# Attention probabilities transposed by VectorE and DRAM in place of TensorE, attention and output one iteration later

**Profile.** The page is one execution under the profiler, slowest core; times in us unless marked ns, Lnnn a source line. Parts: engine busy times, 40 slices in busy tenths (PEclk is TensorE's granted clock), DMA queues, the critical chain, the costliest instruction groups (busy, mean ns, idle before and its releaser), DMA issues.

```text
span 934.0 us, 17541 instructions
## 1 busy us (share of the span) xinstructions
PE 909.1 (97%) x5328; PEld 801.4 (86%) x5328; DVE 608.6 (65%) x1283; ACT 442.9 (47%) x1213; POOL 406.4 (44%) x369
## 2 busy tenths in 40 slices
PE   7799999999999999999999999999999999999788
PEld 5689889898989889898988989898898989898666
DVE  5867575666657566665756666575756666575985
ACT  4556263644636254453626355362636446362542
POOL 1245362634436263543635354453626344362550
PEclk9799999999999999999999999999999999999989
DMA  9450412323050322305041231404123230401102
GB/s 250 77 91 8 69 27 45 51 35 61 0 79 17 49 47 45 51 2 87 6 64 32 45 51 20 70 6 68 27 45 51 34 61 0 80 15 51 62 12 79
DMA packets 278398, 45.94 MB, mean 49 GB/s; under 512 B 269424, under 2 KB 273520, under 8 KB 278384
## 3 DMA queue, kind: packets, MB, share of 16 engines
q1 hardware_dynamic: 278384, 45.77, 26.8%
HBM read 43.65 MB, written 2.10 MB: 49 GB/s over the span
## 4 chain that ended last, share of the span: by engine, by line
PE 90%; DVE 5%; ACT 2%; issue 1%; SPq 1%; DMA 0%; DVEq 0%; ACTq 0%
PE bank L651 74%; PE bank L680 6%; PE bank L681 6%; PE bank L642 3%; DVE acc L1071 1%; SPq L303 1%; DVE acc L1113 0%; DVE weight_f L868 0%; SPq L321 0%; DVE stats L936 0%; DMA raw<-in_L_xattn_w_v 0%; ACT qkT L472 0%; DVE rows L970 0%; DVE qkT L861 0%; DVE xT L861 0%
## 5 line engine op out<-in xcount | busy, mean ns | idle before, releaser
L651 PE MATMUL bank<-ctxT,wkT 128*128 128x512 f32 x768 | 188.2, 394 | 0.0
L651 PE MATMUL bank<-wvT,ctxT 128*128 128x256 f32 x1536 | 187.2, 283 | 0.8 <-POOL wvT L405 0.8
L651 PEld LDWEIGHTS bank<-wvT,ctxT 128*128 128x128 f32 x1536 | 185.5, 192 | 1.2 <-POOL wvT L405 1.2
L651 PE MATMUL bank<-woT,attnT 128*128 128x512 f32 x768 | 178.5, 390 | 2.9 <-POOL attnT L411 2.9
L651 PE MATMUL bank<-xT,wqT 128*128 128x512 f32 x768 | 181.1, 392 | 0.0
L651 PEld LDWEIGHTS bank<-woT,attnT 128*128 128x128 f32 x768 | 143.0, 188 | 32.2 <-issue 2.4
L651 PEld LDWEIGHTS bank<-xT,wqT 128*128 128x128 f32 x768 | 144.1, 189 | 29.4
L651 PEld LDWEIGHTS bank<-ctxT,wkT 128*128 128x128 f32 x768 | 141.7, 188 | 28.4
L861 DVE TENSOR_TENSOR qkT<-bank,qkT 128x512 fp32r<-128x512 f32 x128 | 85.6, 689 | 114.9 <-ACT qkT L472 113.5
L511 ACT ACTIVATE scores_area<-scores_area,neg_max 128x128 f32<-128x128 f32 x256 | 99.9, 391 | 63.1 <-DVE neg_max L890 63.1
L922 DVE TENSOR_TENSOR acc<-bank,acc 128x512 f32<-128x512 f32 x120 | 82.4, 687 | 64.9 <-PE bank L651 64.9
(11 more groups left out here) (74 smaller groups left out, 1257.4 us busy)
## 6 DMA issues: line engine op xcount, KB each, us to landing
raw<-in_L_xattn_w_k SPq DMA_DIRECT2D x64, 128.0 KB, 3.0
raw<-in_L_xattn_w_v SPq DMA_DIRECT2D x64, 128.0 KB, 3.0
raw<-in_L_xattn_w_q SPq DMA_DIRECT2D x64, 128.0 KB, 3.1
raw<-in_L_xattn_w_out SPq DMA_DIRECT2D x128, 64.0 KB, 2.3
acc<-in_x SPq DMA_DIRECT2D x4, 512.0 KB, 5.4
pos<-in_L_xattn_position_bias SPq DMA_DIRECT2D x16, 128.0 KB, 2.1
out<-raw SPq DMA_DIRECT2D x8, 256.0 KB, 2.0
scores_area<-in_ctx SPq DMA_DIRECT2D x4, 256.0 KB, 3.1
```

Source lines behind the costliest of these rows:

```text
L651: last = nc.tensor.matmul(bank, stationary[s], moving[t], start=(m == 0), stop=(m == n - 1))
```

**Starting point.**

- time, median of 3: 936.88 us (lowest 935.39, highest 1286.22)
- the profiled execution, span: 934.0 us
- PE busy: 909.1 us (97%)
- PEld / DVE / ACT / POOL busy: 801.4 / 608.6 / 442.9 / 406.4 us
- 441 to 495 us (about one iteration), PE / DVE / ACT / POOL busy: 54.00 / 34.47 / 25.59 / 24.39 us
- pos transfers of two iterations issued at: 445.81 and 499.49 us
- granted TensorE clock, 441 to 495 us: 1.00
- chain that ended last: PE 90%, DVE 5%, ACT 2%

**Computes.**

```python
def _L0_xattn_ref(hidden_states, key_value_states, attention_mask, position_bias, ln_weight, w_q, w_k, w_v, w_out):
    x = _rmsnorm(hidden_states, ln_weight)
    h_q = (x @ w_q.T).reshape(b, lq, H, DH)
    h_k = (key_value_states @ w_k.T).reshape(b, lk, H, DH)
    h_v = (key_value_states @ w_v.T).reshape(b, lk, H, DH)
    score = jnp.einsum('bqhd,bkhd->bhqk', h_q, h_k) + position_bias[None]
    score = jax.nn.softmax(jnp.where(m, score, -jnp.inf), axis=-1)
    score = jnp.where(m, score, 0.0)
    attn = jnp.einsum('bhqk,bkhd->bqhd', score, h_v).reshape(b, lq, H * DH)
    return hidden_states + attn @ w_out.T
...
x = x + jnp.tanh(g_xattn[0]) * _L0_xattn_ref(_layernorm(x), ctx_4096, mask, ...)
x = x + jnp.tanh(g_ffn[0]) * (_layernorm(x) @ (weight * weight_scale).T + bias)
```

**Modification.** The PT steps leave TensorE. VectorE transposes the normalized probabilities within 32x32 blocks in SBUF. ScalarE's queue stores them to DRAM (256 KB for each half of a head) and loads them back with the blocks at their transposed places, in rows of 32 floats (128 bytes), four transfers of 64 KB for each half. ScalarE then copies the high part, and GpSimd subtracts for the low part. Attention A of a pair's heads and its output O move to the next iteration; the loop has 14 iterations, the prologue takes Q, K and S of both heads of the first pair, the epilogue two pairs' attention. The TensorE step list of the loop is new, and so are the orders of the other engines. Core of the diff:

```diff
-    SECOND_HEAD = [("K", 1, 0), ("Q", 1, 0), ("Q", 1, 1), ("PT", 0, 0), ("PT", 0, 1), ("K", 1, 1)]
-    BODY = (SECOND_HEAD + quarters("A", 0) + quarters("S", 1)
-            + [("Q", 0, 0), ("Q", 0, 1), ("K", 0, 0), ("PT", 1, 0), ("K", 0, 1), ("PT", 1, 1)]
-            + [("A", 1, 0), ("A", 1, 1), ("S", 0, 0), ("S", 0, 1), ("A", 1, 2), ("A", 1, 3),
-               ("S", 0, 2), ("S", 0, 3)]
-            + [("V", j) for j in range(B // 2)] + [("O", b) for b in range(B)])
+    PROJECTIONS = ([("Q", 0, 0), ("Q", 0, 1), ("K", 0, 0), ("K", 0, 1)] + quarters("A", 0) + quarters("S", 0)
+                   + [("Q", 1, 0), ("Q", 1, 1)] + quarters("A", 1) + [("K", 1, 0), ("K", 1, 1)]
+                   + quarters("S", 1) + [("V", j) for j in range(B // 2)])
+    BODY = PROJECTIONS + [("O", b) for b in range(B)]
...
+    blocked_probs = nc.dram_tensor("blocked_probs", [2, 2, P, 512], F32, kind="Internal").ap()
...
         @block.gpsimd
             with pool.Fori(0, LOOPS) as i:
...
+                weight_lo(body_units, ("TQ", 0, 2), i)
+                weight_lo(body_units, ("TK", 0, 2), i)
+                add_bias_and_mask(0, 16 * i + 48, body.done(("S", 1, 3), i))
+                transposed_probs_lo(2 * i + 2, 0)
+                transposed_probs_lo(2 * i + 2, 1)
+                normalize_probs(2 * i + 3)
+                weight_lo(body_units, ("TV", 0, 2), i)
+                weight_lo(body_units, ("TV", 1, 2), i)
...
         @block.scalar
+            def transposed_probs_hi(head, half, last_read):
+                whole, hi, _ = pT_halves(half)
+                if last_read is not None:
+                    act.wait_ge(bank_full, last_read)
+                act.wait_ge(pT_landed[half], 64 * head + 64)
+                nc.scalar.activation(hi, whole, ACT.Copy).then_inc(pT_hi_ready, 1)
+
+            def store_blocks(head, s):
+                for half in range(2):
+                    act.wait_ge(probs_blocked, 2 * head + half + 1)
+                    nc.scalar.dma_start(blocked_probs[s, half], blocked[:, half, :]).then_inc(blocks_stored[half], 16)
+
+            def load_blocks(head, s):
+                for half in range(2):
+                    act.wait_ge(blocks_stored[half], 16 * head + 16)
+                    for j in range(4):
+                        nc.scalar.dma_start(
+                            pT_f32[32 * j:32 * (j + 1), half, :].rearrange("p (b i q) -> p b i q", i=4, q=32),
+                            blocked_probs[s, half].rearrange("(i p) (b j q) -> j p b i q", p=32, j=4, q=32)[j]
+                        ).then_inc(pT_landed[half], 16)
...
             with act.Fori(0, LOOPS) as i:
...
+                for j in range(B // 2):
+                    attention_hi(body, ("A", 1, j), i)
+                split_hi(body, ("K", 1, 1), i)
+                weight_hi(body_units, ("TQ", 0, 2), body.done(("Q", 1, 1), i), i)
+                weight_hi(body_units, ("TK", 0, 2), body.done(("K", 1, 1), i), i)
+                store_blocks(2 * i + 2, 0)
+                exps(2 * i + 3, [0])
+                split_hi(body, ("V", 0), i)
+                load_blocks(2 * i + 2, 0)
+                exps(2 * i + 3, [1])
+                split_hi(body, ("V", 1), i)
+                for half in range(2):
+                    transposed_probs_hi(2 * i + 2, half, body.done(("A", 1, 2 * half + 1), i))
+                split_hi(body, ("V", 2), i)
+                split_hi(body, ("V", 3), i)
+                weight_hi(body_units, ("TV", 0, 2), body.done(("V", 3), i), i)
+                weight_hi(body_units, ("TV", 1, 2), body.done(("V", 3), i), i)
+                store_blocks(2 * i + 3, 1)
...
         @block.tensor
             with pe.Fori(0, LOOPS) as i:
                 pe.wait_ge(w_ready, body_units.first_step + i * len(BODY_UNITS))
+                for half in range(2):
+                    project(body, ("Q", 0, half), i)
...
         @block.vector
+            def block_probs(head, half, first=False):
+                dve.wait_ge(probs_ready, 2 * head + half + 1)
+                if not first:
+                    dve.wait_ge(blocks_stored[half], 16 * head)
+                    dve.wait_ge(pT_ready, 2 * head + half - 1)
+                nc.vector.transpose(blocked[:, half, :].rearrange("p (b n) -> p b n", b=HB),
+                                    probs[:, half * HB:(half + 1) * HB, :]).then_inc(probs_blocked, 1)
...
             with dve.Fori(0, LOOPS) as i:
...
+                split_lo(body, ("K", 1, 1), i)
+                transpose_weights(body_units, ("TQ", 0, 2), 64 * i + 192, i)
+                add_half, maximum = score_steps(body, 1, i, 2 * i + 3)
+                for half in range(2):
+                    add_half(half)
+                    maximum(half)
+                transpose_weights(body_units, ("TK", 0, 2), 64 * i + 192, i)
+                split_lo(body, ("V", 0), i)
+                invert_sums(2 * i + 3, 0)
+                split_lo(body, ("V", 1), i)
+                invert_sums(2 * i + 3, 1)
+                block_probs(2 * i + 3, 0)
+                split_lo(body, ("V", 2), i)
+                block_probs(2 * i + 3, 1)
+                split_lo(body, ("V", 3), i)
+                transpose_weights(body_units, ("TV", 0, 2), 64 * i + 192, i)
+                transpose_weights(body_units, ("TV", 1, 2), 64 * i + 192, i)
                 for b in range(B):
                     accumulate(body, ("O", b), i)
```

More of the change, by code:

```diff
@@ L63, in fillable @@
     def fillable(self, step, *operands, i=0):
-        n = max([self.index[step] - BANKS + 1] + [self.index[s] + 1 for s in operands])
-        return self.first_step + n + i * len(self.steps)
+        n = self.index[step]
+        back = 8 if n >= 8 else 4 if n < 4 else 12
+        n = max([n - back + 1] + [self.index[s] + 1 for s in operands])
+        return max(self.first_step + n, 0) + i * len(self.steps)
 def flamingo_layer(nc, x, ctx_rows, mask, g_xattn, g_ffn, pos_bias, ln_weight, w_q, w_k, w_v, w_out,
@@ new lines, in flamingo_layer @@
+    PROLOGUE_UNITS = [("TK", 0, 0), ("TV", 0, 0), ("TV", 1, 0), ("TQ", 0, 0), ("TK", 1, 0), ("TQ", 1, 0),
+                      ("TQ", 0, 1), ("TK", 0, 1), ("TV", 0, 1), ("TV", 1, 1)]
+    BODY_UNITS = [("TO", 0, 0), ("TO", 1, 0), ("TQ", 1, 1), ("TK", 1, 1),
+                  ("TQ", 0, 2), ("TK", 0, 2), ("TV", 0, 2), ("TV", 1, 2)]
+    EPILOGUE_UNITS = [("TO", 0, 0), ("TO", 1, 0), ("TQ", 1, 1), ("TK", 1, 1), ("TP", 0, 1), ("TP", 1, 1)]
+    assert len(PROLOGUE) % BANKS == 4 and len(BODY) % BANKS == 4
@@ L149, in flamingo_layer @@
         attnT = halves("attnT", [P, 2, B * P])
+        last_attnT = qkT
+        woT_of_last = tuple(t.rearrange("p c n -> p (c n)").rearrange("p (s d) -> p s d", s=2) for t in wvT)
         wfT = tuple(t[:, :, 0:D] for t in xT)
@@ L157, in flamingo_layer @@
         rows = sb("rows", [P, 2, D], F32)
+        blocked = rows
+        pT_f32 = sb("pT_f32", [P, 2, 512], F32)
         ident = sb("ident", [P, P], F32)
@@ L233, in flamingo_layer @@
         probs_ready = sem("probs_ready")
+        probs_blocked = sem("probs_blocked")
+        blocks_stored = [sem(f"blocks_stored{h}") for h in range(2)]
+        pT_landed = [sem(f"pT_landed{h}") for h in range(2)]
+        pT_hi_ready = sem("pT_hi_ready")
+        pT_ready = sem("pT_ready")
         sums_safe = sem("sums_safe")
@@ L290, in blocks, with attn_slot, pT_halves @@
             return bank[:, :, 0, :], bank[:, :, 1, :]
-        def attn_slot(s, j):
-            return [t[:, s, 2 * j * P:(2 * j + 2) * P].rearrange("p (b n) -> p b n", b=2) for t in attnT]
+        def attn_slot(step):
+            kind, s, j = step
+            return [t[:, s, 2 * j * P:(2 * j + 2) * P].rearrange("p (b n) -> p b n", b=2)
+                    for t in (last_attnT if kind == "LA" else attnT)]
+        def pT_halves(half):
+            return [pT_f32[:, half, :].rearrange("p (b n) -> p b n", b=HB)] + [
+                t[:, half * HB:(half + 1) * HB, :] for t in pT]
         block = stack.enter_context(nc.Block())
@@ L405, in weight_lo, with attention_lo, transposed_probs_lo @@
                 nc.gpsimd.tensor_tensor(lo, flat, hi.bitcast(F32), ALU.subtract).then_inc(w_ready, 1)
[L407 to L414, removed]
+            def attention_lo(step, head):
+                hi, lo = attn_slot(step)
+                j = step[2]
+                pool.wait_ge(attn_hi_ready, 4 * head + j + 1)
+                nc.gpsimd.tensor_tensor(lo, attn_sum[:, j, :, :], hi.bitcast(F32),
+                                        ALU.subtract).then_inc(attn_ready, 1)
+            def transposed_probs_lo(head, half):
+                whole, hi, lo = pT_halves(half)
+                pool.wait_ge(pT_hi_ready, 2 * head + half + 1)
+                nc.gpsimd.tensor_tensor(lo, whole, hi.bitcast(F32), ALU.subtract).then_inc(pT_ready, 1)
+            for unit in (("TK", 0, 0), ("TV", 0, 0), ("TV", 1, 0), ("TQ", 0, 0)):
                 weight_lo(pro_units, unit)
@@ L439, in _ @@
```

(219 more changed lines are left out.)

462 lines of the change are left out of this document (179 added, 283 removed), and 4 rows, old and new, of the table EPILOGUE.

**Effect.** Change in run time: +9.2%.

The changed kernel takes 1023.06 us (1020.19 to 1024.31, 4 runs), the kernel before 936.96 us in the same comparison: 1.092 times as long, 95% interval 1.091 to 1.094. That is 86 us more, 13 us beyond the 1010 us that were predicted and inside the range. One execution of the kernel before took 1286.22 us in a slower state and is left out of the ratio.

The account below looks back on a forecast made before the run. TensorE was taken to bound the kernel before; after the change it waits on a chain through the other engines. 936.9 + 66 (loop) + 8 (first iteration) gave about 1010 us, between 955 and 1045.

Parts of the forecast that it names:

- TensorE bounds the kernel before, and its transposes are on the path: TensorE's PT steps: 256 transposes taken out, 64 times 0.44 = 28 us, all on the path that sets the end.
- VectorE and ScalarE lose nothing, GpSimd gains four subtractions of 1.3 us an iteration: Other engines' work: block transposes replace VectorE's PT subtractions, ScalarE's copies stay, GpSimd gains four subtractions of 1.3 us an iteration.
- Eight loads and two stores keep ScalarE about 4.9 us: ScalarE's queue, per head: issuing eight loads and two stores takes about 4.9 us in which it does no copy.
- The chain takes 28 to 30 us against 22.5 us of V and O, so TensorE waits 5 to 7 us for the value weights: Second head's scores to next projection: chain of 28 to 30 us, only about 22.5 us of matmuls; TensorE waits 5 to 7.
- An iteration gets some 4 to 5 us longer: Loop: waits against 1.8 us saved make each iteration some 4 to 5 us longer; fifteen are 60 to 75 us.
- Nearly 1 us at the second head's scores, which follow their K directly: Loop, second head's scores: TensorE waits nearly 1 us more per iteration because they now follow their K directly.
- Once 8 us before the first iteration: First iteration: TensorE waits once for all weights behind the prologue's scores, about 8 us.

**Why the prediction was right, and where its steps missed.**

The prediction had the right mechanism: transfers issued by ScalarE lengthen a chain that closes the loop, and TensorE waits for it. That its sum came within 13 us is in part luck, as the sizes of its terms show.

The main cause of the 86 us: ScalarE's list now holds the issue of the probabilities' loads, 5.4 us for the eight that stand in the middle of the chain from the second head's scores to the next iteration's first projection (Q), and as much again for eight more at the start of the iteration. With all these loads issued by SyncE and nothing else changed the kernel took 962.45 us in place of 1023.06, 61 of the 86 us: 49 in the loop, and the wait of 9.1 us in the epilogue is among the rest. The second cause is that the trip through DRAM (9.7 us from the store's issue to the second half's landing) stood ahead of the next head's normalization in GpSimd's list; with each half's normalization put ahead of a subtraction as well it took 935.95 us, as long as the kernel before (936.08). That order changed alone took 1010.24 us, 13 us less: while the exponentials are held up by the issue, it can give little.

TensorE in the steady loop, means of an iteration in us (the distances of 13 iterations; for the kernel before, of 12):

| kernel | iteration | TensorE busy | TensorE idle | granted clock |
|---|---|---|---|---|
| before | 53.71 | 53.71 | 0.00 | 1.00 |
| changed | 58.07 | 54.58 | 3.49 | 0.98 |
| changed, GpSimd's order changed | 57.28 | 54.43 | 2.85 | 0.98 |
| changed, loads issued by SyncE | 54.55 | 52.69 | 1.86 | 1.00 |
| changed, loads on SyncE and GpSimd's order changed | 52.73 | 52.39 | 0.34 | 1.00 |
| changed, no transfers (blocks not moved) | 52.66 | 52.42 | 0.24 | 1.00 |

The 4.4 us of an iteration are thus 3.5 us of waits and 2.2 us of slower matmuls (54.58 against 52.42), less 1.3 us that the new list without transfers saves (53.71 against 52.42).

- **TensorE bounds the kernel before, and its transposes are on the path: right, mis-sized.** The prediction took 28 us from the chain's 0.44 us for four. With three of every four left out, the kernel before fell by 16.5 us; scaled to all, an estimate of 22 us.
- **VectorE and ScalarE lose nothing, GpSimd gains four subtractions of 1.3 us an iteration: right for GpSimd and ScalarE, VectorE gained work time.** The subtractions measured 1.30 us. VectorE was busy 36.1 us an iteration in place of 34.1: its scalings of 128x4 sums and maxima took 494 and 683 ns on average, before 167 and 331. From the second head's scores to the next Q this held nothing up.
- **Eight loads and two stores keep ScalarE about 4.9 us: right, too low by 1.3 us.** The prediction estimated it from SyncE's 0.51 us for a transfer of 64 KB. Here the loads took 0.67 us each and the two stores 0.82 us together, 6.2 us. The exponentials behind them stood 4.47 us idle. The Trainium skill, page "DMA: Bandwidth & Descriptors", section "Rules for kernel authors", says that spreading transfers over ScalarE, SyncE and GpSimd gives no bandwidth and only saves the sequencer's issue time. By that rule, the move to SyncE had just this time to save, and the trace agrees: the loads landed 2.6 us behind their issue in place of 2.7 (medians), each took 0.60 to 0.64 us to issue on SyncE, and the kernel was 61 us shorter.
- **The chain takes 28 to 30 us against 22.5 us of V and O, so TensorE waits 5 to 7 us for the value weights: right in kind, wrong in size and in what ends the wait.** From 468.8 us, where V follows the scores, to the value weights at 493.90 is 25.1 us, and V and O took 23.1. The wait was 2.35 us, and the last thing that came was VectorE's addition of the fifth O to the sum, about 0.3 us behind the weights: it runs late for the same reason, behind the splits of V, and the next Q may be filled only when the O four banks back in PSUM's ring is out. The prediction did not look at the ring.
- **"An iteration gets some 4 to 5 us longer", fifteen times, 66 us in the sum: 4.4 us measured, partly by other terms, and fourteen times, 61 us.** The prediction's own terms add up to 4.2 to 6.2 us, and the changed loop has 14 iterations. The seam's wait of 2.35 us was smaller than said; three more waits of 0.2 to 0.5 us stand beside it (for attn_sum, for a K split and for V), and less was saved by the transposes. The slower matmuls, 2.2 us an iteration, were left out: 1.1 us of them are the lowered clock (1.6 us in 9 of 13 iterations), some 0.5 us are groups that start anew behind a wait (48 matmuls of O took 11.38 us in two pieces and 11.07 us in one, the 24 of each Q 5.74 us behind a wait and 5.60 to 5.63 us without); the rest is not settled.
- **The clock: missing.** After waits of the same 2.35 us the granted clock stayed at 1.00 in one iteration and fell to 0.50 for the stretch from 552 to 555 us in another, and 24 matmuls took 7.35 in place of 5.75 us. The Trainium skill, page "TensorE: Matmul & The Clock Gate", section "What's actually happening", has the array's clock gated by how busy it has been, at 1.2 GHz or 2.4 GHz. The trace agrees: slices of 1 us from 552 to 557 us show 0.50 or 0.51 and then 1.00. A wait thus can cost more than its length. With the loads on SyncE the seam's wait was 1.3 to 1.8 us and no such Q was left in the steady loop, where the clock was 1.00.
- **Nearly 1 us at the second head's scores, which follow their K directly: right in kind,** 0.5 us, and 0.2 us more for the second half of K.
- **Once 8 us before the first iteration: right in kind, half the size.** It was 16.2 us, and the first Q after it took 8.43 us in place of 5.75. The wait is for the value weights, as said; but splitting them ahead of the softmax took 6 us off it and put 5.2 us in front of the first iteration's scores, and the time did not move (1022.92 us). That the second head's softmax has no V and O to run behind there is the likely reason for the 16.2 us; no run shows it.
- **The latency of the trip: missing.** The prediction priced only the issue. The issue hid most of it, but it set the time once the issue was gone: 962.45 us with the trip, 925.96 us with no transfers. The epilogue was not priced either; there TensorE waited 9.1 us once, for the attention behind the last head's loads.
- **Why nothing is won even at best.** With both causes away an iteration is 1.0 us shorter than before, 14 us over the loop. That goes back outside it, where the waits of 16.2 us ahead of the loop and 4.1 us near the end are new. Over the whole span TensorE is busy 887.8 us in place of 909.1, and idle about as much longer.

So the sum came within 13 us because its chain, 3 to 5 us too long, pushed the forecast up, while a saving too large, a missing clock and a prologue and epilogue at 8 us in place of some 25 pulled it down. The mechanism was right; that the sizes nearly cancelled was luck.

**What to carry to other kernels.**

Transfers that a computing engine issues cost it their issue time, in the place of its list where they stand; 16 loads of 64 KB an iteration were over 10 us of ScalarE's list and decided this kernel, while the engine was only 42% busy. Write down the chain from the last result of an iteration to the first need of the next, through every engine's order, and hold it against what the bounding engine has to do meanwhile. A long trip is free only if nothing else of the chain waits behind it in any list; a swap of two steps on an engine 50% busy was worth 26 us here once the loads were on SyncE, and 13 us while they were not.

**What the runs showed of the hardware.**

- A transpose of 128x128 float32 on TensorE reads as 0.11 us in the chain and gave 0.088 us when it was taken out.
- Loading back 64 KB in 512 rows of 128 bytes took 0.66 us to issue on ScalarE's queue and 0.64 us on SyncE's (medians), a store of 256 KB in 128 rows of 2 KB 0.37 us on ScalarE's. So four times the bytes in a quarter of the rows took less time to issue.
- After an idle time of 2.35 us on TensorE the granted clock fell in 9 of 13 iterations (means of 0.50 to 0.66 over 3 us of the matmuls that followed) and stayed at 1.00 in the other 4 of the same run, with nothing else different in the rows.
- Some of VectorE's instructions on 128x4 elements last until a GpSimd instruction ends: one scaling of the sums took 0.15 us with GpSimd idle (from 462.33 us) and 1.28 us from 483.85, while GpSimd's subtraction ran from 483.80 for 1.27 us. Between 441 and 500 us all four such instructions that met a GpSimd instruction ended within 0.1 us of its end, and the four that met none took 0.15 to 0.17 us. The cause is not shown.
